# Three steps of the last stage's first two products move into the tail of the edge attention

### What is the reference?

```python
def _L1_gnn_ref(hidden, adj, a0, a1, a2, a3):          # edge attention, hidden = layernorm(x)
    ...
    alpha = jax.nn.softmax(alpha, axis=-1)
    return jnp.matmul(alpha, hidden)

def _L1_ffn_ref(x, Wr, br, W1, b1, g1, be1, m1, v1, W2, b2, g2, be2, m2, v2, Wo, bo):   # x = layernorm(x)
    feat = jnp.mean(x, axis=0)
    w = jax.nn.softmax(feat @ Wr + br, axis=-1)
    h = jnp.einsum('bfd,edh->bfeh', x, W1) + b1
    h = jax.nn.relu(_bn(h, g1, be1, m1, v1))
    h = jnp.einsum('bfeh,ehk->bfek', h, W2) + b2
    h = jax.nn.relu(_bn(h, g2, be2, m2, v2))
    y = jnp.einsum('bfeh,ehd->bfed', h, Wo) + bo
    return jnp.einsum('bfed,fe->bfd', y, w)
```

### What was edited?

A first and a second product of steps 0, 1 and 2, with their ReLUs, are issued at the end of the edge attention's block. They use the PSUM tiles `f_T`, which the scores no longer need, and the SBUF tile `f_XN`; the results go to `W1` and `W2`, which the last stage's ring now uses for its slots 0 to 7. The last transposes, `turn_p(G - 1)`, are issued ahead of `attend(G - 2)`. The last stage starts at step 3. The pieces of the expert weights are issued at step numbers later by 3 or 2: `route_sum`, `turn_x` and `route_last` by 3, and `turn_w`, `spread` and `bias` by 2; the exponential on ScalarE by 2. Third products still start at step 20. A function `early_steps` does the same three steps in a block of its own, for the branch of the program that other adjacencies take.

```diff
--- before.py
+++ after.py
@@ -1836,6 +1836,52 @@
 
 
 
+        PRE, STEPS = 3, 2 * E * B
+        u1_ready, h1_ready, u2_ready, h2_ready = (sem("e_" + n) for n in ("u1_ready", "h1_ready", "u2_ready", "h2_ready"))
+
+        def early_h2(j):
+            return (W1, W2)[j // 4][:, j % 4 * HALF:(j % 4 + 1) * HALF]
+
+        def first_early(pe, j, U1):
+            pe.matmul(U1[j % 2], V1[:, j * P:(j + 1) * P], XTN[:, 0:HALF], start=True, stop=True).then_inc(u1_ready, 1)
+
+        def second_early(pe, j, U2, H1):
+            pe.wait_ge(h1_ready, j + 1)
+            pe.matmul(U2[j % 2], V2[:, j * P:(j + 1) * P], H1[j % 2], start=True, stop=True).then_inc(u2_ready, 1)
+
+        def relu1_early(act, j, U1, H1):
+            act.wait_ge(u1_ready, j + 1)
+            if j >= 2:
+                act.wait_ge(u2_ready, j - 1)
+            nc.scalar.activation(H1[j % 2], U1[j % 2], ACT.Relu, bias=bn[:, E + j:E + j + 1], scale=bn[:, j:j + 1]).then_inc(h1_ready, 1)
+
+        def relu2_early(act, j, U2):
+            act.wait_ge(u2_ready, j + 1)
+            nc.scalar.activation(early_h2(j), U2[j % 2], ACT.Relu, bias=bn[:, 3 * E + j:3 * E + j + 1],
+                                 scale=bn[:, 2 * E + j:2 * E + j + 1]).then_inc(h2_ready, 1)
+
+        def early_steps(ctx):
...
+
         def one_kind(ctx):
 
             def tile(name, shape, dt=F32):
@@ -1854,6 +1900,8 @@
             TP = [ctx.enter_context(nc.psum_tensor(f"f_TP{i}", [P, HALF], F32)) for i in range(2)]
             O = ctx.enter_context(nc.psum_tensor("f_O", [P, HALF], F32))
             M = ctx.enter_context(nc.psum_tensor("f_M", [P, HALF], F32))
+            U1, U2 = ([t[:, h * HALF:(h + 1) * HALF] for t in T] for h in range(2))
+            H1 = [XN[:, 0, h * HALF:(h + 1) * HALF] for h in range(2)]
 
             def xn(b):
                 return FT[:, :] if b == 0 else XN[:, b % 2, :]
@@ -2020,9 +2068,19 @@
                         turn(after)
                 attend(G - 3)
                 turn_p(G - 2)
+                pe.wait_ge(y_ready, G - 1)
+                pe.wait_ge(m_read, len(uses))
+                first_early(pe, 0, U1)
+                turn_p(G - 1)
                 attend(G - 2)
-                turn_p(G - 1)
+                pe.wait_ge(y_ready, G)
+                first_early(pe, 1, U1)
+                second_early(pe, 0, U2, H1)
                 attend(G - 1)
+                second_early(pe, 1, U2, H1)
+                first_early(pe, 2, U1)
+                pe.wait_ge(h2_ready, 1)
+                second_early(pe, 2, U2, H1)
 
             @block.scalar
             def _(act):
@@ -2072,6 +2130,12 @@
                 prob(G - 1)
                 copy_p(G - 2)
                 copy_p(G - 1)
+                relu1_early(act, 0, U1, H1)
+                relu1_early(act, 1, U1, H1)
+                relu2_early(act, 0, U2)
+                relu2_early(act, 1, U2)
+                relu1_early(act, 2, U1, H1)
+                relu2_early(act, 2, U2)
 
             @block.vector
             def _(dve):
@@ -2205,6 +2269,8 @@
         with nc.If(several > 0):
             with ExitStack() as ctx:
                 edge_attention(4, ctx, "g_")
+            with ExitStack() as ctx:
+                early_steps(ctx)
         with nc.Else():
             with ExitStack() as ctx:
                 one_kind(ctx)
@@ -2231,16 +2297,12 @@
              bc_read) = (sem("d_" + n) for n in (
                  "dve_step", "mv_ready", "rs_ready", "xn_ready", "m_ps", "m_read", "lg_ps", "lg_ready", "ex_ready", "w_ready",
                  "w3t_ps", "wt3_ready", "bc_ps", "bc_read"))
-            u1_ready, h1_ready, u2_ready, h2_ready, gw_ready, y_mm, bias_added = (sem("e_" + n) for n in (
-                "u1_ready", "h1_ready", "u2_ready", "h2_ready", "gw_ready", "y_mm", "bias_added"))
+            gw_ready, y_mm, bias_added = (sem("e_" + n) for n in ("gw_ready", "y_mm", "bias_added"))
             x_added, stored = ([sem(f"e_{n}{h}") for h in range(2)] for n in ("x_added", "stored"))
 
             def h2(j):
                 k = j % AGO
-                if k < AGO - 8:
-                    return H2[:, k, :]
-                k -= AGO - 8
-                return (W1, W2)[k // 4][:, k % 4 * HALF:(k % 4 + 1) * HALF]
+                return early_h2(k) if k < 8 else H2[:, k - 8, :]
 
             def x_half(j):
                 b, q = j // S, j // E % 2
@@ -2338,26 +2400,26 @@
                         i.then_inc(m_ps, 1)
 
                 pe.wait_ge(late_loaded, 16 * E // 2 * (len(late_loads) + 1))
-                for g in range(G + AGO):
+                for g in range(PRE, G + AGO):
                     if g < G:
                         first(g)
                     if AGO <= g < G + AGO:
                         third(g - AGO)
-                    if 1 <= g <= G:
+                    if PRE < g <= G:
                         second(g - 1)
-                    if g == 1:
+                    if g == PRE + 1:
                         route_sum()
-                    if g == 3:
+                    if g == PRE + 3:
                         for h in range(2):
                             turn_x(h)
-                    if g == 5:
+                    if g == PRE + 5:
                         route_last()
-                    if g == 9:
+                    if g == PRE + 8:
                         turn_w()
-                    if 10 <= g < 18:
+                    if PRE + 9 <= g < PRE + 17:
                         for k in range(2):
-                            spread(2 * (g - 10) + k)
-                    if g == 12:
+                            spread(2 * (g - PRE - 9) + k)
+                    if g == PRE + 11:
                         bias()
 
             @block.scalar
@@ -2378,12 +2440,12 @@
                     nc.scalar.activation(h2(j), U2[j % 2][:, :], ACT.Relu, bias=bn[:, 3 * E + e:3 * E + e + 1],
                                          scale=bn[:, 2 * E + e:2 * E + e + 1]).then_inc(h2_ready, 1)
 
-                for g in range(G + 1):
+                for g in range(PRE, G + 1):
                     if g < G:
                         relu1(g)
-                    if 1 <= g <= G:
+                    if PRE < g <= G:
                         relu2(g - 1)
-                    if g == 7:
+                    if g == PRE + 6:
                         act.wait_ge(lg_ready, 1)
                         nc.scalar.activation(EX[:, :, :], LG[:, :, :], ACT.Exp).then_inc(ex_ready, 1)
```

More of the change, by code:

```diff
@@ L1835, in _ @@
                 add(LAST, NT - 1)
+        PRE, STEPS = 3, 2 * E * B
[17 more added lines that the diff above has]
+        def early_steps(ctx):
+            U1, U2 = ([ctx.enter_context(nc.psum_tensor(f"p_{n}{i}", [P, HALF], F32))[:, :] for i in range(2)] for n in ("U1", "U2"))
+            H1 = [sb(f"p_H1{i}", [P, HALF], F32, ctx)[:, :] for i in range(2)]
+            block = ctx.enter_context(nc.Block())
+            @block.tensor
+            def _(pe):
+                for j in range(PRE):
+                    if j >= 2:
+                        pe.wait_ge(h1_ready, j - 1)
+                    first_early(pe, j, U1)
+                    if j >= 2:
+                        pe.wait_ge(h2_ready, j - 1)
+                    second_early(pe, j, U2, H1)
+            @block.scalar
+            def _(act):
+                for j in range(PRE):
+                    relu1_early(act, j, U1, H1)
+                    relu2_early(act, j, U2)
         def one_kind(ctx):
```

### What does the profiler show before the change?

The page is one execution under the profiler, slowest core; times in us unless marked ns, Lnnn a source line. Parts: engine busy times, 40 slices in busy tenths (PEclk is TensorE's granted clock), DMA queues, the critical chain, the costliest instruction groups (busy, mean ns, idle before and its releaser), DMA issues. The chain is left out here.

```text
span 1131.0 us, 19511 instructions
## 1 busy us (share of the span) xinstructions
PE 1057.0 (93%) x6321; PEld 736.1 (65%) x6321; DVE 679.5 (60%) x2122; ACT 742.5 (66%) x1074; POOL 387.2 (34%) x468
## 2 busy tenths in 40 slices
PE   4798888888999999699999999999999999999998
PEld 4465555555677777377777777776566666666667
DVE  4688899777644353478888888763533333333236
ACT  4998889776565545367777777775665655555651
POOL 4123878887570505345555654111000000000000
PEclk9999999899999999899999999999999999999999
DMA  8968998621366764223233222110000000000001
GB/s 307 358 250 290 374 332 308 247 110 62 87 224 189 201 180 143 82 73 84 83 82 86 82 75 75 57 38 1 0 1 19 10 10 19 10 10 19 10 10 37
DMA packets 69142, 131.11 MB, mean 116 GB/s; under 512 B 9918, under 2 KB 30764, under 8 KB 68012
## 3 DMA queue, kind: packets, MB, share of 16 engines
q1 hardware_dynamic: 60268, 111.96, 29.6%
q0 software_dynamic: 8192, 16.79, 5.1%
q10 hardware_dynamic: 576, 1.05, 0.3%
HBM read 77.60 MB, written 52.17 MB: 115 GB/s over the span
## 5 line engine op out<-in xcount | busy, mean ns | idle before, releaser
L2291 PEld LDWEIGHTS eY<-Vo,dGW 128*128 128x128 f32 x1024 | 132.4, 191 | 54.1 <-issue 52.9
L536 POOL DMA_INDIRECT sorted_x<-V,AT_I x128 | 125.5, 980 | 55.1 <-issue 37.0
L2291 PE MATMUL eY<-Vo,dGW 128*128 128x128 f32 x1024 | 134.2, 276 | 0.1
L2274 PE MATMUL eU<-XTN,V 128*128 128x512 f32 x256 | 130.9, 593 | 0.9 <-PEq L2209 0.9
L1927 POOL DMA_INDIRECT W<-sorted_y,ROW_I x96 | 101.0, 1052 | 88.8 <-PE f_T L1987 70.1
L2282 PE MATMUL eU<-H,V 128*128 128x512 f32 x256 | 131.1, 594 | 0.0
L2461 DVE TENSOR_TENSOR dGW<-H,WBC 128x512 f32<-128x512 f32 x80 | 55.3, 692 | 124.9 <-PE eY L2291 124.8
L725 PE MATMUL O<-Y,HS 128*128 128x512 f32 x256 | 127.9, 619 | 0.0
L2006 PEld LDWEIGHTS f_O<-f_XN,f_PT 128*128 128x128 f32 x896 | 107.8, 192 | 25.3 <-issue 20.7
L2059 ACT COPY f_PT<-f_TP 128x512 f32<-128x512 f32 x128 | 68.7, 589 | 73.2 <-PE f_TP L1996 73.2
L2370 ACT ACTIVATE H<-eU,bn 128x512 f32<-128x512 f32 x128 | 99.5, 778 | 25.5 <-PE eU L2274 16.2
(11 more groups left out here) (306 smaller groups left out, 2051.2 us busy)
## 6 DMA issues: line engine op xcount, KB each, us to landing
XTN<-in_adj SPq DMA_DIRECT2D x64, 512.0 KB, 6.1
masks<-NMW SPq DMA_DIRECT2D x8, 2048.0 KB
f_MK<-masks SPq DMA_DIRECT2D x60, 256.0 KB, 2.8
sorted_y<-zero SPq DMA_DIRECT2D x39, 256.0 KB
NMW<-sorted_x SPq DMA_DIRECT2D x39, 256.0 KB, 2.8
sorted_y<-NMW SPq DMA_DIRECT2D x39, 256.0 KB, 2.6
X<-in_x SPq DMA_DIRECT2D x8, 512.0 KB, 7.0
out_x<-X SPq DMA_DIRECT2D x16, 256.0 KB, 2.3
```

What stands on the lines that cost most here:

```text
L536: g_.indirect_dma_start(sorted_x, bass.IndirectOffsetOnAxis(ap=AT_I[b % 2][:, kt:kt + 1], axis=0), XR[b % 2][:, t * P:(t + 1) * P], None). ...
L2274: pe.matmul(U1[j % 2][:, :], V1[:, e * P:(e + 1) * P], XTN[:, b * N + q * HALF:b * N + (q + 1) * HALF], start=True, stop=True).then_inc(u1 ...
L2291: i = pe.matmul(Y[q][:, t * P:(t + 1) * P], GW[:, j % 2, t * P:(t + 1) * P], Vo[:, e * P:(e + 1) * P], start=(e == 0 and t == 0), stop=(e ...
```

### How long did it take before?

| | before |
|---|---|
| measured, median of 3 (lowest, highest) | 1135.92 us (1135.53, 1136.57) |
| profiled execution, its own time | 1132.9 us |
| its span in the profile | 1131.0 us |
| PE busy | 1057.0 us (93%) |
| DVE busy | 679.5 us (60%) |
| ACT busy | 742.5 us (66%) |
| TensorE clock granted, mean | 0.991 |
| last stage, first product to the end | 778.98 to 1131.0 us |

### What was predicted before the run?

The prediction took TensorE to bound the kernel before and after the change. It summed 1135.9 + 0.3 (front) + 1.1 (first third product) = 1137.3 us and predicted 1137.2 us, range 1135.5 to 1138.4.

### Did it help?

Run time stayed within half a per cent, up by 0.21%.

The changed kernel takes 1138.46 us (median of 36 runs, 1135.47 to 1140.91) against 1135.69 us before (36 runs, 1133.7 to 1138.72): a ratio of 1.0021, 95% interval 1.0015 to 1.0027, which is 2.4 us (1.7 to 3.1) longer. (The two medians lie 2.8 us apart, the two means 2.4.) The forecast was 1137.2 us.

What follows compares the result with a forecast made beforehand.

Steps and rivals of the forecast that it cites:

- The two old gaps: Behind the last two transposes, each waiting for ScalarE's copy: first products fill both, winning 0.5 us each, 1.0 in all.
- The uncovered ReLU of step 2: Last step in the old block: nothing covers its ReLU, so its second product waits 1.1 us beyond its slot.
- The crossing of the block and the tail as a whole: Block's end, now on ScalarE: 2.3 us against 0.86, 1.45 lost where 1.1 was before; whole front loses 0.3 us.
- The first third product: Step 20, with the last spreads now at step 19: TensorE waits about 1.1 us for VectorE's copies and first weighting.
- The transposes of the weights: One step closer to the last logits, margin about 0.4 us: if they wait too, another 1.3 us, giving 1138.6 us.
- the bound of 0.2%: Limit for calling the whole kernel's time changed: chances 0.07 faster beyond it, 0.77 within it, 0.16 slower beyond it.

Runs made afterwards that it cites:

- extra matmuls: Kernel after plus two matmuls into an unread PSUM tile, before and behind step 2's second product: 1137.72 us, ratio 1.0024; run again 1138.38 us, ratio 1.0020.
- extra matmuls and order: Kernel after plus two unread matmuls around step 2's second product, and step 19's second product ahead of the first third product: 1135.99 us, ratio 1.0009.
- the other order at step 20: Kernel after with only step 19's second product put ahead of the third product of step 0: 1137.46 us, ratio 1.0011.

### Why was the prediction right in the mechanism and short in the size?

**What the seam lost.** Main cause: the change moves work into waits but makes new ones that TensorE pays. Call the seam the stretch from the start of tile 61's product with the features, which no change touches, to the start of the third product of step 1. Without a fall of the clock it takes 60.10 us after the change and 58.25 before, 1.85 us more, and the 303.1 us behind it are the same. Of that, 1.30 us lie at the first third product, which waits for the last expert weights. The other 0.54 lie at the tail of the edge attention: step 2 waits 1.12 us for its own ReLU and the crossing into the last stage costs 0.47 more, against about 1.0 won in the old gaps. An experiment acted on each. With the second product of step 19 put ahead of the first third product, the extra matmuls being in both kernels, the seam falls from 60.22 to 59.37 us and the ratio from 1.0024 (1.0015 to 1.0033) to 1.0009 (1.0000 to 1.0018); the intervals still overlap. With two steps instead of three neither the uncovered ReLU nor the wait at the third product is there: the seam is 57.60 us, and the ratio 0.9995 (0.9984 to 1.0005), no loss.

The seams account for the timed runs: 1.97 us more (extra matmuls) would be a ratio of 1.0017, measured 1.0024 and 1.0020; 1.12 more (extra matmuls and order) 1.0010, measured 1.0009; 0.65 less (two steps) 0.9994, measured 0.9995. Each lies inside the interval measured.

**The two old gaps: right in size.** The prediction gave 0.5 us for each wait behind the transposes, and had a first product fill each. The next work now starts 0.87 and 0.88 us behind the transposes' start instead of 1.37: 1.0 us won. But only one gap is filled by a first product (775.64). The other went because the last transposes were moved ahead of the product of tile 62, which covers their copy.

**The uncovered ReLU of step 2: right.** Nothing covers the ReLU between the first and the second product of the last item, and the forecast was 1.1 us beyond the slot. The second product starts 1.98 us behind the first (783.53 to 785.51), against a slot of 0.86, so 1.12.

**The crossing of the block and the tail as a whole: too small.** Forecast 2.3 us from the last second product to the last stage, measured 2.43 us (785.51 to 787.94). TensorE goes on 0.52 us after ScalarE's ReLU ends (787.42), not 0.40 as after VectorE's add. The crossing thus lost 0.47 us more than before the change, not 0.35. The prediction's own three terms (1.1 for the ReLU, 0.35 for the crossing, 1.0 won) add up to 0.45 us lost. It took 0.3, between that and 0.2 from a tracking of the tiles whose working it does not show. Measured were 0.54: `turn_x`, the transposes of the last batch's normalised rows, start 23.21 us behind tile 61's product in the profile without the fall and 17.51 before, and three first and three second products more stand between (5.16 us).

**The first third product: right in kind, 0.2 us short.** Forecast: 1.1 us, because the spreads of the last expert weights now stand in the step right ahead of it and VectorE must still copy them and weight a tile. Measured: 1.03 us of idle time, but a start 1.19 us late (2.05 against 0.86 us behind the first product of step 20), and the next product follows it after 1.00 us instead of 0.89. That is 1.3 us. With the second product of step 19 put ahead of it the wait fell to 0.17 us, and 0.86 of the 1.3 us were won back.

**The transposes of the weights: no wait.** The prediction's way to 1138.6 us had them wait as well, another 1.3 us. They did not: from `turn_x` to the first product of step 20 are 32.12 us in the second profile of the kernel after and 37.27 before, and the difference is six products (5.16 us). That the median of 1138.46 comes near that figure is chance.

**What the sum left out.** The seam without the fall gives 1.85 us, a ratio of 1.0016, and the measured ratio is 1.0021 (1.0015 to 1.0027). The forecast of 1.4 us, rounded down to 1137.2, took small terms low, 0.24 us at the tail and 0.2 at the third product. A fall of the clock was no term of it. Its range ended at 1138.4 us: the median of 1138.46 lies 0.06 above it, and 1135.92 us, from which the forecast started, times 1.0021 is 1138.3, just inside. It was too narrow on the slow side. The measured ratio lies on the bound of 0.2% itself, to which the prediction gave 0.77 on the inner and 0.16 on the slow side, and its interval does not decide between them.

**What stays open.** In two of three profiles (two kernels) where the 0.96 and 1.34 us of idle time stand unfilled, the granted clock then was 0.50 for some 3 us, which costs 1.42 us (a seam of 61.52 against 60.10); in the three profiles with extra matmuls in those waits, in the one with two steps, and before the change, it was not. That fits idle time as the trigger, but with the same idle times one profile kept 1.00, so the trigger is not shown. The Trainium skill, page "TensorE: Matmul & The Clock Gate", section "HAM oscillation — how this bites in real kernels", tells of a kernel whose waits for DMA, about 3 to 5 us each, put TensorE's clock back to the lower level every time. The waits here are shorter, and the clock fell behind them in two profiles of three. If the fall came in each execution, the seam of 61.52 us would make a ratio of 1.0029, above the interval measured in 36 runs, and filling the waits would have won about 1.3 us. It won nothing that can be measured: the ratios were 1.0024 and 1.0020 with the extra matmuls, 1.0021 and 1.0020 without. So the fall is not the main cause of the 2.4 us, and its share is not settled. Nor is it settled whether the 0.5 us between the seam and the ratio are real: they are inside the interval.

**What misled in the profiles.** The seam starts 3.26 us later in the profiled execution after (772.88 against 769.62), though no instruction ahead of it was changed. It started at 770.43 to 774.57 in the other profiles of changed kernels. The only profiled execution of before was a quick one: its span was 1131.0 us at a granted clock of 0.991, where the spans of 35 executions of the same kernel averaged 1133.7 us at 0.9865. The spans of the kernel after averaged 1137.4 us in 9 executions at 0.984 and 1135.1 us in 10 at 0.988. A small cost ahead of the seam can thus be neither seen nor ruled out in the profiles.

### What carries over to other kernels?

When work moves ahead over a block's end, follow the chain that now ends the block: the last item must not carry its own uncovered dependency, and the crossing waits for whichever engine ends last. Moving three steps costs more than moving two if the third has nothing left to hide behind: the seam took 60.10 us with three and 57.60 with two. And when an early start shortens a loop's head, look at what stood at fixed steps. Two whole steps stood between the last spreads and their first use. With one left there was no wait, with none the wait cost 1.3 us.

Compare two profiled executions over a stretch with fixed ends before and behind the change, not by their spans: here the spans differed by 6.5 us, the seams by 1.85 (3.27 with the fall of the clock), and the timed runs by 2.4. A loss that one profile shows, such as that fall, needs a second profile and a timed run of a kernel without it before it is called the cause.

### What did the runs show of the hardware?

Of three profiled executions with the same two waits (0.96 and 1.34 us of idle TensorE, 1.1 us apart), two then had a granted clock of 0.50 for some 3 us and one did not. A gap of 1.34 us alone (two steps) was followed by 1.00 in its one profile. The price of a fall was read directly: two first products and a second took 4.35 and 4.28 us from start to start of the next work in the two executions with it, and 2.93 in the one without it.

At the turn of the block TensorE's first matmul started 0.40 us behind the end of VectorE's add where that ended last (one profile), and 0.52 us behind the end of ScalarE's ReLU where that did (four profiles: both of the kernel after, two steps, the other order at step 20).
